# Softmax sums by matmul with ones, gates spread by lane shuffles, norm weights on tokens, scores in 32-row tiles

**Trace summary.** How to read it: one execution, slowest core, us unless ns; L and a number is a source line. 1 busy time by engine, 2 the same in 40 slices (tenths; PEclk the granted TensorE clock), 3 DMA queues, 4 the chain that set the end, 5 groups by cost and what they waited for, 6 DMA issues and landing times.

```text
span 45.1 us, 980 instructions
## 1 busy us (share of the span) xinstructions
PE 40.9 (91%) x321; PEld 28.6 (63%) x321; DVE 25.7 (57%) x90; ACT 28.4 (63%) x74; POOL 16.9 (37%) x28
## 2 busy tenths in 40 slices
PE   0899998799999999999999999999999999999900
PEld 0326785453859658997696499676666676657600
DVE  0001262998999969998853019177950452769720
ACT  3900227989799943769959993996059959920000
POOL 5907247002999100047005938300598660000000
PEclk9999999999999999999999999999999999999999
DMA  0387899700000000000000000000000000000021
GB/s 0 49 197 254 134 314 396 293 33 0 0 0 0 0 15 0 0 0 0 0 7 0 0 7 0 0 0 15 0 0 0 0 0 0 0 0 0 0 58 58
DMA packets 1380, 2.06 MB, mean 46 GB/s; under 512 B 288, under 2 KB 992, under 8 KB 1376
## 3 DMA queue, kind: packets, MB, share of 16 engines
q1 hardware_dynamic: 1376, 2.01, 15.0%
HBM read 1.88 MB, written 0.13 MB: 45 GB/s over the span
## 4 chain that ended last, share of the span: by engine, by line
PE 90%; DVE 2%; issue 1%; POOL 1%; DVEq 0%; POOLq 0%
PE bank L990 17%; PE bank L1007 17%; PE bank L780 10%; PE bank L849 8%; PE bank L968 5%; PE bank L863 4%; PE bank L773 3%; PE bank L876 3%; PE bank L924 2%; PE bank L916 2%; PE bank L953 2%; PE bank L797 2%; PE bank L934 2%; PE bank L1034 2%; PE bank L837 1%; PE bank L888 1%
## 5 line engine op out<-in xcount | busy, mean ns | idle before, releaser
L428 ACT ACTIVATE hg<-bank,cb 128x256 f32<-128x256 f32 x32 | 12.2, 488 | 3.7 <-PE bank L990 3.7
L990 PE MATMUL bank<-xn,w1g 64*128 64x256 f32 x64 | 8.0, 389 | 0.0
L1007 PE MATMUL bank<-hg,w2s 128*64 128x256 f32 x64 | 7.8, 385 | 0.0
L990 PEld LDWEIGHTS bank<-xn,w1g 64*128 64x128 f32 x64 | 5.8, 186 | 1.7 <-issue 0.7
L269 POOL TENSOR_TENSOR gate<-eq 128x512 f32<-128x512 f32 x4 | 4.1, 1040 | 6.6 <-DVE eq L644 6.6
L780 PE MATMUL bank<-warm 128*128 128x512 bf16 x11 | 4.7, 553 | 1.6 <-POOL warm L236 1.3
L1007 PEld LDWEIGHTS bank<-hg,w2s 128*64 128x64 f32 x64 | 4.2, 136 | 2.4 <-issue 0.5
L658 DVE SCALAR_TENSOR_TENSOR yg<-bank,par,gateT 128x256 f32<-128x256 f32 x8 | 3.8, 482 | 3.0 <-PE bank L1007 2.9
L277 POOL TENSOR_TENSOR rstd<-var,neghalf 128x2 f32<-128x2 f32 x4 | 2.8, 702 | 5.8 <-DVE var L589 5.8
L849 PE MATMUL bank<-kmask,qblk 128*128 128x512 f32 x8 | 4.1, 620 | 0.0
L650 DVE COPY gateT<-bank 128x512 f32<-128x512 f32 x4 | 2.7, 685 | 1.4 <-PE bank L968 1.4
(11 more groups left out here) (107 smaller groups left out, 71.4 us busy)
## 6 DMA issues: line engine op xcount, KB each, us to landing
w1s<-w SPq DMA_DIRECT2D x1, 512.0 KB, 5.0
w2s<-w SPq DMA_DIRECT2D x1, 512.0 KB, 5.8
xd<-x_double SPq DMA_DIRECT2D x1, 256.0 KB, 5.0
xs<-x_split SPq DMA_DIRECT2D x1, 193.0 KB, 2.5
wq<-wqkv SPq DMA_DIRECT2D x1, 192.0 KB, 3.0
out<-res SPq DMA_DIRECT2D x2, 64.0 KB, 1.5
cst<-consts SPq DMA_DIRECT2D x1, 109.5 KB, 2.9
par<-params SPq DMA_DIRECT2D x1, 32.0 KB, 2.2
```

The costliest lines, as they stand in the source:

```text
L428: act.activation(hg[:, n % G_RING, k, i, :], H[n % 2][i][:, k * B * NH:(k + 1) * B * NH], ACT.Gelu, bias=cb[:, c:c + 1]).then_inc(a_g, 1)
L990: mm = pe.matmul(H[n % 2][i][:, k * B * NH:(k + 1) * B * NH], w1g[rows, c:c + P], xn2[rows, f, :], start=True, stop=True)
L1007: mm = pe.matmul(Y[n % 2][i * C:(i + 1) * C, 0:B * NH], w2s[:, chunk(p, k, i), :], hg[:, n % G_RING, k, i, :], start=(k == 0), stop=(k == ...
```

**Old kernel.**

| | us |
|---|---|
| median of 3 runs | 48.47 |
| lowest and highest | 47.22, 48.59 |
| profiled execution, its own time | 46.89 |
| span of the profiled execution | 45.1 |
| busy: TensorE / weight loads / VectorE / ScalarE / GpSimd | 40.9 / 28.6 / 25.7 / 28.4 / 16.9 |
| granted TensorE clock, share of full speed | 1.00 |

**Task.**

```python
x = x + conv_attention(ln_over_channels(x))      # batch 2, 64 channels, 256 tokens
#   q, k, v = bn(conv1x1(x)); split into 4 areas of 64 tokens, 8 heads of 8
#   attn = softmax(q k^T / sqrt(8)) over the 64 tokens of the area
#   out = bn(conv1x1(attn v))
t = to_tokens(x)
t = t + ffn(layernorm(t))
#   logits = xt @ Wr + br; softmax; top 2; the two weights are normalised
#   xn = layernorm(xt)
#   xe = xn * ln_g[e] + ln_b[e]                  # 8 experts
#   h  = gelu(xe @ W1[e] + b1[e])                # 64 -> 256
#   y  = h @ W2[e] + b2[e]                       # 256 -> 64
#   out = sum over the two picked experts of weight * y
x = from_tokens(t)
```

**Patch.**

- The sums of exponentials are made by TensorE with a tile of ones, already spread over the rows of each head; VectorE inverts them out of PSUM (128 x 128 for each half) and scales the output. The row sums, the copy that spread them and their transposes go.
- Scores use four tiles of 32 rows for an area (two groups of four heads, two images), so q needs no block form and the masked k is half as wide. v is projected in tiles of 64 rows. The attend stage uses 16 products of 64 columns (8 of values, 8 of ones) for an area in place of 4 of 128.
- The gates of all experts of a half are put in columns of one 128 x 128 tile for each image, transposed once, and spread by a lane shuffle of VectorE for each pair of experts.
- The norm weights and biases are put on the tokens (xe), by VectorE and GpSimd, and no longer on W1 and b1. The matmuls that added up the expert bias go.
- Output projection, centring, squares and logits use 64-row tiles of each image; x_double is no longer loaded.
- The order of steps changes on every engine; six filler matmuls stand ahead of scores and turns in place of one.

The diff, cut to its core:

```diff
-            sp.dma_start(xd[:, :, :], x_double).then_inc(l_xd, 16)
...
+            def expert_input(f, p):
+                pool.wait_ge(v_xn2, f + 1)
+                pool.tensor_scalar(xe[:, f, p, :], xn2[:, f, :], par[:, LNG + p:LNG + p + 1], par[:, LNB + p:LNB + p + 1],
+                                   ALU.mult, ALU.add).then_inc(xe_ready[f][p], 1)
...
-            def inverse_sums(f):
-                act.wait_ge(p_rz, f + 1)
-                act.activation(rzs[:, f, :], RZ[:, f * AH * P:(f + 1) * AH * P], ACT.Copy,
-                               scale=bnst[:, 2:3]).then_inc(a_rzs, 1)
...
             exp_table()
             squares1(0)
             squares1(1)
+            k_out(0)
             q_out(0)
-            k_out(0)
+            q_out(1)
             k_out(1)
-            projection_scale()
-            q_blocks(0)
-            q_out(1)
+            k_shifted()
+            q_shifted(1)
             v_blocks(0)
-            k_shifted()
-            q_blocks(1)
-            scaled_wp()
+            v_blocks(1)
             exp(0)
             exp(1)
-            v_blocks(1)
+            scaled_wp()
             turned(0)
             turned(1)
-            inverse_sums(0)
             exp(2)
+            exp(3)
+            gelu_table()
             squares2(0)
-            centred2(0)
-            exp(3)
             turned(2)
             turned(3)
-            gelu_table()
-            inverse_sums(1)
+            centred2(0)
+            centred2(1)
+            squares2(1)
             tanh(0)
             gelu(0, 0)
-            centred2(1)
-            squares2(1)
             gelu(0, 1)
+            tanh(1)
             gelu(0, 2)
             gelu(0, 3)
-            tanh(1)
             gelu(1, 0)
             gelu(1, 1)
             gelu(1, 2)
...
-            def prob_sum(a):
-                dve.wait_ge(a_p, a + 1)
-                dve.tensor_reduce(rsum[:, a, :], prob[:, a % 2, :].rearrange("p (h j) -> p h j", h=HEADS),
-                                  AX.X, ALU.add).then_inc(v_sum, 1)
-            def prob_inverse(f):
-                areas = slice(AH * f, AH * (f + 1))
-                dve.wait_ge(v_sum, AH * (f + 1))
-                dve.reciprocal(rz[:, areas, :], rsum[:, areas, :]).then_inc(v_rz, 1)
-            def prob_spread(f):
-                areas = slice(AH * f, AH * (f + 1))
-                dve.wait_ge(v_rz, f + 1)
-                dve.tensor_copy(rzw[:, areas].rearrange("p a h r -> p (a h) r"),
-                                rz[:, areas, :].rearrange("p a h -> p (a h)")[:, :, None]
-                                .broadcast_to((P, AH * HEADS, P // HEADS))).then_inc(rzw_ready, 1)
+                dve.tensor_tensor(sdif[:, a % 2].rearrange("p (g h) j -> p g h j", g=2), area_scores(a),
+                                  rowmax[:, a, :].rearrange("p (g h) -> p g h", g=2)[:, :, :, None]
+                                  .broadcast_to((P, 2, HQ, T)), ALU.subtract).then_inc(v_sub, 1)
+            def sum_inverse(f):
+                dve.wait_ge(p_o, AH * (f + 1))
+                dve.reciprocal(rzs[:, f, :], OT[f][:, 2 * P:2 * P + NH]).then_inc(v_rz, 1)
             def normalise(f):
                 dve.wait_ge(p_o, AH * (f + 1))
-                dve.wait_ge(a_rzs, f + 1)
-                dve.tensor_tensor(on[:, f].rearrange("p a b i -> p (a b i)"), OT[f][:, 0:AH * P],
-                                  rzs[:, f, :], ALU.mult).then_inc(v_on, 1)
+                dve.wait_ge(v_rz, f + 1)
+                dve.scalar_tensor_tensor(out=on[:, f, :], in0=OT[f][:, 0:NH], scalar=bnst[:, 2:3], in1=rzs[:, f, :],
+                                         op0=ALU.mult, op1=ALU.mult).then_inc(v_on, 1)
...
+            def gate_parts(f):
+                dve.wait_ge(picks_ready[f], 2)
+                dve.tensor_tensor(eqs[:, f, 0], eq[:, f, 0], eq[:, f, 1], ALU.add).then_inc(parts_ready[f], 1)
+                dve.tensor_tensor(eqs[:, f, 1], eq[:, f, 0], eq[:, f, 1], ALU.subtract).then_inc(parts_ready[f], 1)
+            def gates_made(f):
                 dve.wait_ge(a_th, f + 1)
-                dve.tensor_scalar(g12[:, f, 0, :], th[:, f, :], 0.5, 0.5, ALU.mult, ALU.add)\
-                    .then_inc(v_g12, 1)
-                dve.tensor_scalar(g12[:, f, 1, :], th[:, f, :], -0.5, 0.5, ALU.mult, ALU.add)\
-                    .then_inc(v_g12, 1)
-            def gates2(f):
-                dve.wait_ge(v_g12, 2 * f + 2)
-                for i in range(2):
-                    dve.wait_ge(v_eq, 4 * f + 2)
-                    dve.tensor_tensor(eq[:, f, i], eq[:, f, i],
-                                      g12[:, f, i, :, None].broadcast_to((P, B, E)), ALU.mult)\
-                        .then_inc(v_eq, 1)
-            def gates_turned(f, i):
-                dve.wait_ge(p_gate, 2 * f + i + 1)
-                dve.tensor_copy(gateT[:, f, 2 * i:2 * i + 2, :].rearrange("p e n -> p (e n)"),
-                                GATE[:, :]).then_inc(gate_turned[i], 1)
...
             score_max(0)
-            normed1(1)
+            score_max(1)
             score_sub(0)
-            score_max(1)
             score_sub(1)
-            prob_sum(0)
-            prob_sum(1)
+            score_max(2)
+            score_max(3)
+            score_sub(2)
+            score_sub(3)
             projected_shift()
-            prob_inverse(0)
-            prob_spread(0)
-            score_max(2)
-            score_sub(2)
+            sum_inverse(0)
             normalise(0)
-            score_max(3)
-            score_sub(3)
-            prob_sum(2)
-            bias_sum()
             variance2(0)
-            prob_sum(3)
-            prob_inverse(1)
-            prob_spread(1)
+            sum_inverse(1)
+            normalise(1)
             normed2(0)
+            expert_input(0, 0)
             router1(0)
             router2(0)
             router3(0)
             router4(0)
-            normalise(1)
-            gates1(0)
             router5(0)
-            gates2(0)
             variance2(1)
-            gates_turned(0, 0)
-            mix(0, 0)
+            gate_parts(0)
+            gates_made(0)
             router1(1)
             router2(1)
             router3(1)
+            router4(1)
+            gates_spread(0, 0)
+            gates_spread(0, 1)
+            gates_spread(0, 2)
+            gates_spread(0, 3)
+            router5(1)
             normed2(1)
-            router4(1)
-            gates1(1)
-            router5(1)
-            gates2(1)
-            gates_turned(0, 1)
+            mix(0, 0)
+            expert_input(1, 0)
+            gate_parts(1)
+            gates_made(1)
             mix(0, 1)
             mix(0, 2)
+            added(0, 0)
+            added(0, 1)
+            gates_spread(1, 0)
+            gates_spread(1, 1)
+            gates_spread(1, 2)
+            gates_spread(1, 3)
             mix(0, 3)
-            gates_turned(1, 0)
-            gates_turned(1, 1)
+            added(0, 2)
             mix(1, 0)
             mix(1, 1)
-            added(1, 0)
             mix(1, 2)
-            added(1, 1)
             mix(1, 3)
             result(0)
             result(1)
...
+            def fill_idle():
+                pe.wait_ge(a_qs, 2)
+                pe.wait_ge(v_vare, 2)
+                fill(bank[4])
...
-                pe.matmul(VP[f][:, 0:P], xn[:, f * NH:(f + 1) * NH], wq[:, 2, :], start=True, stop=True)\
-                    .then_inc(p_v, 1)
+                for i in range(AH):
+                    for h in range(2):
+                        mm = pe.matmul(VP[f][h * T:(h + 1) * T, i * C:(i + 1) * C],
+                                       xn[:, (AH * f + i) * T:(AH * f + i + 1) * T], wq[:, 2, h * C:(h + 1) * C],
+                                       start=True, stop=True)
+                mm.then_inc(p_v, 1)
...
-                pe.matmul(S[a % 2][:, :], qblk[:, a].rearrange("p b i -> p (b i)"),
-                          kmask[:, a].rearrange("p h j -> p (h j)"), start=True, stop=True)\
-                    .then_inc(p_s, 1)
+                    pe.wait_ge(v_xn, 2)
+                    pe.wait_ge(v_kr, 2)
+                cols = slice((a % AH) * HQ * T, (a % AH + 1) * HQ * T)
+                for g in range(2):
+                    for b in range(B):
+                        rows = slice(b * C + g * Q, b * C + (g + 1) * Q)
+                        mm = pe.matmul(S[a // AH][b * C:(b + 1) * C, g, cols], qaff[rows, a * T:(a + 1) * T],
+                                       kmask[rows, a].rearrange("p h j -> p (h j)"), start=True, stop=True)
...
-                for h in range(HP):
-                    mm = pe.matmul(OT[f][32 * h:32 * h + 32, i * P:(i + 1) * P], vblk[:, a * HP + h, :],
-                                   probT[:, a % 2, h, :], start=True, stop=True)
+                if a == 0:
+                    pe.wait_ge(g_zero, 4)
+                for kind in range(2):
+                    for s in range(2):
```

(180 more changed lines are left out.)

381 lines of the change are left out of this document (160 added, 221 removed).

**After the run.** Run time went down by 3.1%.

The changed kernel takes 45.34 us (median; 45.23 to 45.75) against 47.63 us (46.57 to 48.59) for the kernel before in the same comparison. The ratio is 0.969, with a 95% interval of 0.963 to 0.975. It lies nearer to 1 than the quotient of the medians (0.952) because it leaves out runs more than 1.5% above the fastest of their kernel, and the kernel before varied more. The span of the profiled execution went from 45.1 to 43.9 us, at a granted clock of 1.00 in both.

The account below looks back on a forecast made before the run. TensorE was taken to bound the kernel almost end to end (90% of the chain). Its savings less the added attend and filler work gave about 4 us net, about 3 us off at the end: 45.4 us, range 43.4 to 47.5.

Parts of the forecast that it names:

- the gates: Gate transposes on TensorE (L968, 5% of the span): from sixteen to four, 1.7 us less.
- The scores: Score passes on TensorE, 0.96 us a pair: four overlapping 32-row tiles take about half, 1.6 us less over four areas.
- the sum of what arrives: Whole kernel: TensorE loses about 4 us net, not all reaches the end, about 3 us off expected.
- the filler matmuls: Extra filler matmuls on TensorE: cost about 0.5 us where no wait hides them.
- the expert bias products: Expert bias matmuls on TensorE (L773, 3% of the span): they go, 1.4 us less.
- the reciprocals: VectorE in attention gains two reciprocals of 128 columns; the slower case has them several times longer than a copy.
- the sentence on the other side: Strongest way to about 49.5 us: attend stage at 3.4 us, reciprocals several times a copy, first gelu over 1 us later.
- The first gelu: ScalarE does both halves' centring before it, so gelu starts only slightly earlier; the slower case has over 1 us later.
- The expert inputs: On GpSimd and VectorE: cost about the w1 scaling's 479 ns each, but follow the norm, adding about 0.3 us latency.
- The attend stage: TensorE, 16 to 64 half-width instructions per two areas: 0.57 us doubles by width, quadruples by count; +1.1 to +3.4, say +2.

**Why the prediction was right on the time and off on its terms.**

The forecast was 45.4 us; the measured median is 45.34 us. The direction and its main cause, less TensorE time, were right. That the time itself came within 0.1 us is in part luck. The gain was forecast too large: about 3 us off a median of 48.47 us over three runs, where the medians of the full comparison are 2.3 us apart (47.63 to 45.34) and the ratio of 0.969 makes it about 1.5 us. The lower start and the smaller gain cancelled.

**The main cause** is less work for TensorE in the expert stage. From the first hidden matmul to the last four expert outputs it fell from 15.66 to 13.32 us, with TensorE full in both kernels. The largest part is the gates: four transposes in place of sixteen, 0.74 us of the chain (two groups of 0.37) in place of 2.26. These are the groups of the kernel before (start us, us):

```profile
25.96 0.59 PE bank L968 x4
...
29.36 0.49 PE bank L968 x4
...
33.93 0.59 PE bank L968 x4
...
37.46 0.59 PE bank L968 x4
```

With the transposes repeated until there were sixteen again the changed kernel took 46.65 us, 1.3 us more, though GpSimd's spreading of the gates stayed away; in the trace 1.15 of the 1.30 us put on TensorE arrived. So TensorE's time for the gates lies on the path. Taking it off gave less: the kernel before without twelve of its sixteen transposes, with GpSimd's spreading kept, was about 1.0 us faster (0.5 to 1.6), and in its profiled execution 0.60 of about 1.5 us arrived, since TensorE then waited longer for gelus and for VectorE. That the shorter way of the gates through GpSimd and VectorE helped the rest to arrive is not excluded. The rest of that stage (logits and variance rows on 64 rows, 0.88 us of the chain before and 0.24 after; the second half's projection of 0.64 us, now ahead of the stage) was read from the chains alone and not tried.

**The scores.** The prediction had four tiles of 32 rows at half the time, 1.6 us less over four areas. The chain shows 1.09 and 1.02 us for a pair of areas, against 1.77 us for the first pair and 0.96 and 0.97 us for the other two areas before: 2.11 in place of 3.70 us. The size was right.

```profile
9.40 1.77 PE bank L849 x4
...
15.15 0.97 PE bank L849 x2
```

Their time lies on the path: with every tile done twice the changed kernel took 47.30 us, 2.0 us more, and its trace shows 1.72 us more for 1.74 us more on TensorE. How much of the 1.59 us saved reached the end a run with added work can't tell. The Trainium skill (TensorE: Matmul & The Clock Gate, section "Part 3: Packing small matmuls — row/col tiling") says that small matmuls in different 32 x 32 tiles of the array run at the same time. The trace agrees, since four tiles of 256 columns take about half as long as one product of 512.

**The step that failed: the sum of what arrives.** The prediction took 4 us off TensorE and let 3 of them reach the end. TensorE's busy time fell by 2.7 us (40.9 to 38.2). In it the filler matmuls, which only keep TensorE busy, rose from 4.7 to 6.2 us (11 and 15 records), with 0.3 us more of them on the chain. The other work fell by about 4.2 us, an estimate from these figures, where the prediction had 4.5. So the work was summed about rightly; what failed is how much of it arrives. Two terms were mis-sized.

First, the expert bias products were counted at 1.4 us. They stood on the chain of the kernel before with 1.56 us (start us, us):

```profile
12.23 0.12 PE bank L773 x2
...
14.80 0.34 PE bank L773 x4
...
16.91 0.31 PE bank L773 x2
...
18.23 0.79 PE bank L773 x8
```

Leaving out seven of eight made that kernel only 0.5 us faster (ratio 0.989, interval 0.983 to 0.995): ScalarE's squares of 0.48 us, covered before, came onto the chain. The products stood there because TensorE was doing them, while most of what followed would have waited anyway. A chain that follows one busy engine shows order, not the price of each step.

Second, the reciprocals stood only in the sentence on the other side ("several times longer than a copy"), and not in the sum. One of 128 x 128 takes 957 ns; the kernel before inverted the sums while they were 16 columns wide, in 248 ns:

```profile
L567 DVE RECIPROCAL rz<-rsum 128x16 f32<-128x16 f32 x2 | 0.5, 248 | 0.0
```

With copies of 293 ns in their place the changed kernel took 44.06 us: what the two cost beyond copies is 1.28 us of its 45.34. Both lie on the path. The first stands ahead of the first half's projection, whose squares ScalarE does before it copies the second half's turned probabilities for the second attend stage. The second is on the path because VectorE's list has it, and the scaling behind it, ahead of the norm that the first hidden matmul waits for. The Trainium skill (VectorE: DVE Perf Modes, section "First, the fixed hardware budget") says that the reciprocal is an iterative divide with a repeat count of 8. The trace shows 3.3 times a copy and agrees in so far as it is the slower one.

**The first gelu.** It was to start slightly earlier; it starts 0.87 us later in the trace (23.55 to 24.42 us), and 0.52 us later counted from the first scores. The prediction named the order, both halves' centring ahead of it, but not its price. That stage, from the end of the first attend to the first hidden matmul, is the one that got longer, by 1.1 us.

**The expert inputs** were priced at 0.3 us of latency. Without them the changed kernel took 45.47 us against 45.34: they cost nothing that can be measured, as the first gelu waits for the second half. On GpSimd one takes 589 ns, where 479 was assumed.

**The attend stage** was given +1.1 to +3.4 us, and +2 in the sum. It went from 0.57 to 1.07 and 1.19 us for two areas, +1.1 in all: the lower end, so width and not the number of instructions sets it. This term was 0.9 us too dear and made up for part of the two others. The ones also took VectorE's four row sums of 683 ns away. Of the three things that the prediction named for the way to 49.5 us, the dear attend stage did not come, the reciprocals did, and the late first gelu in part.

What stays open is the price of GpSimd's shift of q (0.78 us on the chain ahead of the first scores; the traces of either kernel and its variants reach these at 9.35 to 9.88 us and show no difference), and whether another order on VectorE, TensorE and ScalarE would take the second reciprocal off the path. Neither was tried.

**What to carry to other kernels.**

Price a step by the stage, not by its share of a chain that runs along a busy engine: 1.30 us of gate transposes added where that engine was full cost 1.15 to 1.3 us, but about 1.4 us of bias products taken away gave 0.5, since other waits took their place. Moving a sum from VectorE to TensorE saves the sums, but look at the width that is inverted: 16 columns took 248 ns, 128 took 957 ns. The narrow way had its own price in the kernel before, a copy of 294 ns to spread and transposes of 0.59 us on the chain for the two halves; which is cheaper in all was not tried. When a step is put ahead of another in an engine's list, look at what the later one releases; here the second half's reciprocal stood ahead of the first half's norm.

**What the runs showed of the hardware.**

A reciprocal of 128 x 128 float32 out of PSUM took 957 ns, a copy of the same 293 ns. A lane shuffle of 128 x 256 out of PSUM took 445 ns. In the attend stage 64 instructions of 64 columns took 1.07 us, 17 ns each. On GpSimd the addition of one column to 128 x 128 (one operation) took 770 ns, yet a multiplication and addition on 128 x 256 took 589 ns; why the smaller one is slower no run tells.
